# A Hough-transform block on eight cores: the 3x3 convolution as sixteen 32x32 tiles from one padded image, in place of shifted copies

## The chip, the cores and the metric

The kernel runs on the 8 cores of one Trainium2 chip. Each core gets the whole batch of 8 images, rotated so that its own image stands first, computes all batch statistics for itself, and writes the result of its own image alone. No core waits for another. The metric is the device time in microseconds of the slowest core; smaller is better. TensorE is called PE below, VectorE DVE, ScalarE ACT, GpSimd POOL and SyncE SP.

## What is computed

Everything is float32. `x` has the shape (8, 128, 32, 32). Cut to what matters:

```python
y = conv1x1(x, W_to, b_to)                      # 128 -> 32 channels
total = maximum(vote.sum(axis=0), 1)            # vote: 1024 pixels x (89 rho x 30 theta), a 0/1 matrix times 8
ht = einsum('bcp,pq->bcq', relu(y), vote) / total
z = relu(batchnorm(conv(ht, W_filt 9x1 along rho)))
iht = einsum('bcq,pq->bcp', z, vote) / 32       # back to 32x32
h2 = conv3x3(concat([y, iht]), W_cat)           # 64 -> 32 channels
x = batchnorm(x + conv1x1(h2, W_from))          # statistics over the whole batch
# second block, own image: Haar transform, 1x1 fusion, spatial and channel gates, projection, inverse Haar, + x
```

## The kernel before

**Layout.** The 32 work channels of 4 images fill 128 partitions, so 8 images make two groups g; partition 32j+c is channel c of image 4g+j. PE takes float32 products in two passes (each such matmul is two records in the trace) or, with operands split into a rounded high part and a low part (`rT`, `ht4`, `zT`, `h2`), in fp32r products of one pass each; high times high, and the low parts added.

**Stages.** `project_in` (L551) makes y, 32 of 128 columns of the array a matmul, four images side by side at `tile_position=(0, 32j)`. `transposes_r` turns relu(y), `hough(c)` (L590) multiplies it by the kept part of the vote matrix in four chunks c (one for each rho residue), both groups in each. The votes come in eight halves (`load_votes`), behind all eight images on SP's queue, and are rounded to fp32r by ACT and DVE (`round_votes`). `vote_totals` (L605) sums the votes, DVE makes `total` of it (L1170 to L1173). The Hough result is evicted to `ht` and moved by 16 DMAs (`move`, on SP) so that the rho residue becomes the partition group (`htm`), then normalized by DVE and POOL (`ht_norm`, L343). The rho convolution (L661) is 9 matmuls for each image, 72 in all. Batch statistics of z follow on DVE, with two tiny PE products (L672); ACT normalizes (L963). `transposes` (L685) and `back` (L703) bring z back to pixels in three windows for each group, 16 products each. The result goes into `pad` again (L875).

**The 3x3 convolution.** `conv3` (L612) has 96 rows: three copies of the image, each moved by one line (dy), so that only dx is left to loop over. The copies are SBUF to SBUF DMAs, `shift_y` for y (9 of 272 KB, three on SP, six on POOL, and three more copied by ACT, `y_same`) and `shift` for iht (24 of 136 KB, 16 on SP, 8 on POOL). Each call issues four matmuls, one for each image of a group, in the array's four column tiles; 24 calls in all, 12 for each of the two inputs. The y half is spread by hand: before the rho convolution, between the statistics, between the transposes.

**The tail.** `h2` is evicted with a high and a low part (ACT, DVE, POOL), and `project_h2` (L802) multiplies it by a block form of W_from, three fp32r products of full height for each of 16 half images. DVE adds x and bias and sums (L1313, 512 columns each), ACT squares (L1043). Then the norm, `keep_clock` (L560: matmuls whose result is not used), the second block (L822 to L852), and the output from two queues (L456, L1086).

**The looks.** Every vote outside the kept part must be zero and every kept vote exact in the rounded form. 15 pieces of 520 KB (`rest`) are loaded into 8 buffers and looked at, 10 by ACT (L886), 5 by DVE (L1246); POOL reduces the findings, and PE, ACT and DVE each read a flag (`flag_of`, L328) and branch over a slow general version (PE at L727). In the kernel before this branch stands between `back` and the iht half of the convolution, and the loads of late pieces and the shifts wait for looks.

## Time and profile before

| | us |
|---|---|
| median of 3 runs | 157.81 (156.75 to 158.38) |
| profiled execution, its own time | 158.31 |
| its span, core 1, the slowest | 156.5 |
| spans of the eight cores | 150.2 to 156.5 |
| PE / DVE / ACT / POOL busy | 120.8 / 72.3 / 69.0 / 31.9 |
| DMA, whole kernel | 29.38 MB, mean 188 GB/s |
| read from HBM | 21.35 MB |

A time is that of the slowest core; the profile is one execution, and 1.8 us of its time lie outside its span. An engine's share is a mean over stages that have different limits, so the stages are read one by one.

### The profile page before, as it was taken

To read this page: it belongs to the slowest core of one execution; us is meant where nothing else is said; L and a number is where in the kernel's file an instruction comes from. 1 tells how busy PE (TensorE), PEld (TensorE's weight loads), DVE (VectorE), ACT (ScalarE), POOL (GpSimd) and SP (SyncE) were. 2 spreads that over 40 slices of the span, in tenths; PEclk is the share of its full clock that TensorE was granted. 3 is DMA by queue.
4 is the path that set the end of the run, shared out by engine and by line. 5 is a ranking of instruction groups with operands and counts; after the bars stand their busy time and mean duration, and the time that the engine had idled before them with its cause. 6 is when DMAs were issued, how large, how long until landed. Compare 5 with 4: busy or idle time off the path is not lost.

```text
span 156.5 us, 2015 instructions; the slowest of 8 cores (150.2 to 156.5 us)
## 1 busy us (share of the span) xinstructions
PE 120.8 (77%) x727; PEld 79.2 (51%) x727; DVE 72.3 (46%) x152; ACT 69.0 (44%) x131; POOL 31.9 (20%) x62
## 2 busy tenths in 40 slices
PE   0199999998059999989975889600999999999820
PEld 0012449997012499825854768400226538887610
DVE  0041569677005987752537361301017458932281
ACT  0030647599001278779416570301015579872140
POOL 6100005400004700000000040150523003047083
PEclk9999999999655999999997799995579999999995
DMA  4899999999989988899999989999930000000003
GB/s 29 249 336 293 338 332 325 224 219 214 214 209 211 226 220 352 181 227 223 217 332 350 336 257 213 241 239 214 253 85 8 0 0 0 0 6 0 0 0 134
DMA packets 9603, 29.38 MB, mean 188 GB/s; under 512 B 1893, under 2 KB 3277, under 8 KB 9229
## 3 DMA queue, kind: packets, MB, share of 16 engines
q1 hardware_dynamic: 8581, 26.28, 62.3%
q0 software_dynamic: 864, 2.79, 8.3%
q8 instruction: 8, 0.13, 0.4%
q10 hardware_dynamic: 144, 0.13, 0.2%
q14 instruction: 6, 0.05, 0.1%
HBM read 21.35 MB, written 0.52 MB: 140 GB/s over the span
## 4 chain that ended last, share of the span: by engine, by line
PE 44%; DMA 32%; SPq 6%; ACT 5%; issue 4%; POOL 4%; DVE 2%; POOLq 0%; ACTq 0%
PE bank L612 14%; DMA late_piece<-rest 12%; DMA img_y<-pad 10%; PE bank L661 8%; PE bank L802 8%; DMA X<-x 6%; PE bank L551 6%; DMA img_i<-pad 5%; PE bank L560 4%; SPq L332 4%; POOL img_y L337 2%; ACT late_piece L886 1%; SPq L414 1%; PE bank L822 1%; PE bank L837 1%
## 5 line engine op out<-in xcount | busy, mean ns | idle before, releaser
L703 PE MATMUL bank<-tiles,zT 120*128 120x512 f32 (+2 forms) x96 | 20.5, 372 | 1.2 <-DVE zT L1241 1.2
L612 PE MATMUL bank<-img_i,w 96*32 96x512 f32 x96 | 13.8, 728 | 9.1 <-issue 9.1
L703 PEld LDWEIGHTS bank<-tiles,zT 120*128 120x128 f32 x96 | 16.6, 201 | 5.1 <-DVE zT L1241 1.5
L612 PE MATMUL bank<-img_y,w 96*32 96x512 f32 x96 | 14.1, 724 | 6.3 <-DMA img_y<-pad 6.3
L551 PE MATMUL bank<-X,wto 128*32 128x512 f32 x32 | 12.6, 684 | 7.7 <-DMA X<-x 7.7
L590 PE MATMUL bank<-ring,rT 128*128 128x180 f32 (+4 forms) x128 | 14.8, 276 | 0.0
L590 PEld LDWEIGHTS bank<-ring,rT 128*128 128x128 f32 x128 | 14.5, 191 | 0.2 <-issue 0.2
L1043 ACT ACTIVATE devs<-X,small 128x512 f32<-128x512 f32 x16 | 11.4, 711 | 3.5 <-DVE X L1313 1.9
L612 PEld LDWEIGHTS bank<-img_i,w 96*32 96x32 f32 x96 | 3.5, 129 | 17.7 <-issue 17.7
L661 PEld LDWEIGHTS bank<-ht,w_rho_r 128*128 128x128 f32 x72 | 12.0, 188 | 0.9 <-issue 0.8
L1313 DVE SCALAR_TENSOR_TENSOR X<-bank,vec,X 128x512 f32<-128x512 f32 x16 | 11.2, 748 | 2.4 <-PE bank L802 2.4
L661 PE MATMUL bank<-ht,w_rho_r 128*128 128x360 f32 (+1 forms) x72 | 12.3, 331 | 0.0
L332 POOL DMA_DIRECT2D img_i<-pad x8 | 4.2, 528 | 39.8 <-ACT pad L875 39.8
L802 PE MATMUL bank<-h,wfrom_r 128*128 128x512 f32 x48 | 12.0, 401 | 0.0
L802 PEld LDWEIGHTS bank<-h,wfrom_r 128*128 128x128 f32 x48 | 8.8, 188 | 4.4 <-issue 2.5
L551 PEld LDWEIGHTS bank<-X,wto 128*32 128x32 f32 x32 | 2.9, 121 | 15.6 <-issue 12.6
L858 ACT ACTIVATE ht<-htm 128x360 fp32r<-128x360 f32 x8 | 3.9, 498 | 14.4 <-DVE htm L343 14.4
L612 PEld LDWEIGHTS bank<-img_y,w 96*32 96x32 f32 x96 | 3.2, 128 | 13.2 <-issue 13.2
L886 ACT ACTIVATE late_piece<-late_piece 128x1040 f32<-128x1040 f32 x8 | 8.5, 1066 | 2.9 <-DMA late_piece<-rest 2.9
L343 POOL TENSOR_TENSOR htm<-htm,total 128x360 f32<-128x360 f32 x4 | 4.9, 1238 | 19.9 <-DMA htm<-ht 19.9
L560 PE MATMUL bank<-h,wfrom_r 128*128 128x512 f32 x31 | 8.8, 413 | 0.0
L343 DVE TENSOR_TENSOR htm<-htm,total 128x360 f32<-128x360 f32 x4 | 3.5, 904 | 9.8 <-DMA htm<-ht 9.8
(163 smaller groups left out, 177.1 us busy)
## 6 DMA issues: line engine op xcount, KB each, us to landing
late_piece<-rest SPq DMA_DIRECT2D x11, 520.0 KB, 12.3
X<-x SPq DMA_DIRECT2D x8, 512.0 KB, 11.2
img_i<-pad SPq DMA_DIRECT2D x16, 136.0 KB, 7.2
back_piece<-rest SPq DMA_DIRECT2D x4, 520.0 KB, 15.3
tiles_in<-votet SPq DMA_DIRECT2D x1, 1920.0 KB, 13.3
img_y<-pad POOLq DMA_DIRECT2D x6, 272.0 KB, 10.3
raw<-votec SPq DMA_DIRECT2D x4, 360.0 KB, 15.4
htm<-ht SPq DMA_DIRECT2D x16, 90.0 KB, 4.1
```

Source lines behind the costliest of these rows:

```text
L332: return queue.dma_start(image[CW * dy:CW * dy + CW, J * g + j, :, :].rearrange("p r c -> p (r c)"), pad[CW * j:CW * j + CW, g, dy:dy + HH ...
L343: ops.tensor_tensor(htm[:, b, :], htm[:, b, :], total[:, 0:SEG], ALU.mult).then_inc(sem(done), 1)
L551: mm = nc.tensor.matmul(bank[2 * g + h][CW * j:CW * j + CW, :], wto[:, :], X[:, J * g + j, 512 * h:512 * h + 512], start=True, stop=True, ...
L560: nc.tensor.matmul(o, weights, data, start=True, stop=True)
L590: mm = nc.tensor.matmul(bank[o + g][:, cols[k]], rT[:, l, k, g, :], votes_of(ring, c, k), start=(k == 0 and l == 0), stop=(k == KP - 1 and ...
L612: mm = nc.tensor.matmul(bank[6 - 2 * g + h][CW * j:CW * j + CW, :], w3[:, part, dx, :], img[0:3 * CW, J * g + j, 16 * h:16 * h + 16, dx:dx ...
L661: mm = nc.tensor.matmul(bank[b % 4][:, c0:c0 + n], w_rho_r[:, wl, s, :], ht4[:, hl, b, ZSEG - n:ZSEG], start=first, stop=(s == 2 and hl == 1))
L703: mm = nc.tensor.matmul(bank[banks + r][:, a * BR * BC:b * BR * BC], zT[0:WROWS, g, n, l, t, :, :].rearrange("p j c -> p (j c)"), tiles[0: ...
L802: mm = nc.tensor.matmul(bank[i % 4][:, :], wfrom_r[:, wl, j, :], h2[:, hl, g, h, :], start=(n == 0), stop=(n == 2))
L886: nc.scalar.activation(pieces[SLOTS[i]][:, :], pieces[SLOTS[i]][:, :], ACT.Abs, accum_out=rest[:, NCH + i:NCH + i + 1]).then_inc(sem("rest ...
L1043: nc.scalar.activation(devs[:, i % 2, :], X[:, J * (t // 2) + j, 512 * (t % 2):512 * (t % 2) + 512], ACT.Square, bias=small[:, 20:21], acc ...
L1313: V.scalar_tensor_tensor(v, bank[i % 4][:, :], vec[:, V_BFROM:V_BFROM + 1], v, ALU.add, ALU.add, accum_out=vsum[:, i:i + 1]).then_inc(sem( ...
```

## The change

- The shifted copies go. `conv_step` takes one of nine taps of both groups at once from one padded image (`pad`, and `pad_i` for iht) with 16 matmuls, each on one 32x32 tile of the array: the row tile is the image j of a group, the column tile q is group and half image. Image j writes to bank 4+j. The 16 are issued image by image: all four column tiles of a row tile, then the next row tile. 9 steps for y, 9 for iht.
- The same for the way from `ht` to `htm`: `spread` does it with 16 identity products on 32x32 tiles, and DVE normalizes straight from PSUM. POOL normalizes nothing.
- The images of group 1 are loaded behind the votes; the Hough product runs a whole group at a time, and the rho convolution of group 0 comes before group 1 is projected, transposed and multiplied.
- The product back issues its low parts row half by row half; one of the four results goes to `pad_i` by DVE.
- The last projection is `wfrom` (32 rows) on four row tiles, plain float32; h2 has no low part. DVE and ACT take whole images (1024 columns over two banks), 8 instead of 16.
- The looks: ACT looks at 7 pieces, DVE at 8 in four pairs, one `scalar_tensor_tensor` for a pair; each of the four looks at the votes reads two halves at once. One look of ACT stands in the statistics, three and three DVE ones in the way back, the others behind `iht_to_pad`. The flag is read, and the three engines branch, at the end, behind the output; the slow version then repeats the tail (`tail(1)`).
- `keep_clock` groups are set anew: four of 384 columns before the first projection, some between stages, 11 instead of 20 before the second block.

The core of the diff:

```diff
+Y_BANKS, RT_BANKS = (0, 1), (4, 5, 2, 3)
+HOUGH_BANKS = ((2, 3, 4, 5), (4, 5, 0, 1))
+TOTAL_BANK, ZAGG_BANK = 6, 0
+Z_BANKS = (7, 6, 7, 6, 6, 7, 2, 3)
+SLOTS = (0, 1, 2, 5, 3, 4, 6, 7, 8, 9, 0, 1, 2, 5, 3)
+ACT_LOOKS = (0, 1, 2, 5, 10, 11, 14)
+DVE_LOOKS = ((3, 4), (6, 7), (8, 9), (12, 13))
+NLOOK = len(ACT_LOOKS) + len(DVE_LOOKS)
+LOOKS_STATS = 1
+BACK_LOOKS = (1, 1, 1)
+DVE_BACK_LOOKS = (1, 1, 5)
+Y_FIRST, Y_STATS, Y_LAST, Y_BACK = 1, (1, 1), 1, (2, 1, 1)
...
+            for b in range(J, B):
+                sp.dma_start(X[:, b, :], ins["x"][b]).then_inc(sem(f"x_in{b}"), 16)
+            sp.dma_start(w3[:, :, :, :], ins["w3"]).then_inc(sem("w3_in"), 16)
+            sp.dma_start(wfrom[:, :], ins["wfrom_t"]).then_inc(sem("wfrom_in"), 16)
+            for c in range(NCH):
+                for half in range(2):
+                    wait_rounded(sp, c, half)
+            sp.wait_ge(sem("looked"), NCH)
             load_tiles(0)
+            for i in range(4):
+                load_piece(i)
+            sp.wait_ge(sem("rT_ps"), 4)
+            load_piece(4)
+            load_piece(5)
+            sp.wait_ge(sem("hough_ps"), G * NCH)
             load_tiles(1)
             load_tiles(2)
+            sp.wait_ge(sem("z_ps"), B)
+            for i in range(6, NPIECE):
+                load_piece(i)
...
-            def shift_iht(g):
-                sp.wait_ge(sem("iht_sb"), 2 * g + 2)
-                for j, dy in copies[:SP_COPIES[g]]:
-                    shift(sp, img_i, g, j, dy).then_inc(sem(f"iht_img{g}_sp"), 16)
...
+            def hough(g, t):
+                if g and t == 0:
+                    pe.wait_ge(sem("ht_norm"), J)
+                if g and t == 2:
+                    pe.wait_ge(sem("y_sb"), 4)
+                for l in range(2):
+                    if l or t >= 2:
+                        pe.wait_ge(sem("rT_lo"), 2 * g + 2)
+                    for k in range(KP):
+                        if l == 0 and k % KH == 0:
+                            pe.wait_ge(sem("rT_hi"), 2 * g + 1 + k // KH)
+                        if g == 0 and l == 0 and k % KH == 0:
+                            wait_rounded(pe, t, k // KH)
+                        a, b = KEPT[t][k]
+                        mm = nc.tensor.matmul(bank[HOUGH_BANKS[g][t]][:, a * NTH:b * NTH], rT[:, l, k, g, :], votes_of(ring, t, k),
+                                              start=(k == 0 and l == 0), stop=(k == KP - 1 and l == 1),
+                                              skip_group_check=True)
+                mm.then_inc(sem("hough_ps"), 1)
+            def spread(g):
+                pe.wait_ge(sem("ht_act"), 2 * g + 2)
+                pe.wait_ge(sem("ht_dve"), 2 * g + 2)
+                for j in range(J):
+                    for t in range(RB):
+                        mm = nc.tensor.matmul(bank[HOUGH_BANKS[g][j]][CW * t:CW * t + CW, 0:SEG],
+                                              ident[CW * j:CW * j + CW, CW * j:CW * j + CW], ht[CW * j:CW * j + CW, t, :],
+                                              start=True, stop=True, tile_position=(CW * j, CW * t), skip_group_check=True)
+                    mm.then_inc(sem("spread_ps"), 1)
...
-            def conv3(part, img, g, h, dx):
-                for j in range(J):
-                    mm = nc.tensor.matmul(bank[6 - 2 * g + h][CW * j:CW * j + CW, :], w3[:, part, dx, :],
-                                          img[0:3 * CW, J * g + j, 16 * h:16 * h + 16, dx:dx + WW],
-                                          start=(part == 0 and dx == 0), stop=(part == 1 and dx == 2),
-                                          tile_position=(0, CW * j))
-                return mm
-            for j in range(J):
-                project_in(0, [j])
-                keep_clock(WARM_START[j], bank[7][0:CW, :], wto[:, :], X[:, 0, 0:512])
-            pe.wait_ge(sem("ident_ok"), 1)
-            transposes_r(0)
-            project_in(1)
-            transposes_r(1)
-            hough(0)
-            pe.wait_ge(sem("y_sb"), 4)
-            hough(1)
-            hough(2)
-            vote_totals()
-            hough(3)
-            def conv3_y(g, steps=range(6)):
-                for n in steps:
-                    conv3(0, img_y, g, n // 3, n % 3)
-            pe.wait_ge(sem("w3_in"), 16)
-            pe.wait_ge(sem("y_img_sp"), 16 * SP_Y_COPIES)
-            pe.wait_ge(sem("y_img_pool"), 16 * (len(y_copies) - SP_Y_COPIES))
-            pe.wait_ge(sem("y_same"), 3)
+            def conv_step(part, image, tap):
+                dy, dx = tap // 3, tap % 3
+                for n in range(NQT * J):
+                    j, q = n // NQT, n % NQT
+                    g, h = q // 2, q % 2
+                    mm = nc.tensor.matmul(bank[4 + j][CW * q:CW * q + CW, :], w3[CW * j:CW * j + CW, part, tap, :],
+                                          image[CW * j:CW * j + CW, g, HP * h + dy:HP * h + dy + HP, dx:dx + WW],
+                                          start=(part == 0 and tap == 0), stop=(part == 1 and tap == 8),
+                                          tile_position=(CW * j, CW * q), skip_group_check=True)
+                return mm
+            keep_clock(WARM_START, bank[TOTAL_BANK][:, 0:TOTCOLS], ones[:, :], ones[:, 0:1].to_broadcast([128, TOTCOLS]))
+            pe.wait_ge(sem("wto_in"), 16)
+            project_in(0, [(j, h) for j in range(J) for h in range(2)])
+            warm_ones = lambda n: keep_clock(n, bank[7][:, 0:256], ones[:, :], ones[:, 0:1].to_broadcast([128, 256]))
+            warm_ones(WARM_RT)
+            for t in range(RB):
+                hough(0, t)
+            vote_totals()
+            spread(0)
+            warm_ones(WARM_SPREAD[0])
+            pe.wait_ge(sem("w_rho_r"), 2)
+            rho_conv(0)
+            rho_conv(1)
+            project_in(1, [(j, h) for h in range(2) for j in range(J)])
+            rho_conv(2)
+            pe.wait_ge(sem("ht_norm"), 2)
+            transposes_r(1)
+            rho_conv(3)
+            for t in range(RB):
+                hough(1, t)
+            spread(1)
+            pe.wait_ge(sem("z_sb"), 3)
+            warm_ones(WARM_SPREAD[1])
+            for b in range(J, B):
+                rho_conv(b)
+            def conv_y(n):
+                for _ in range(n):
+                    conv_step(0, pad, next(y_steps))
...
-            conv3_y(1, [3, 4])
-            keep_clock(WARM_BACK, bank[1][:, 0:SEG], rT[:, 0, 0, 0, :], w_rho_r[:, 0, :, :].rearrange("p s m -> p (s m)")[:, 0:SEG])
...
-            conv3_y(1, [5])
+            conv_y(Y_BACK[0])
...
+            conv_y(Y_BACK[1])
             pe.wait_ge(sem("zT_lo"), 2 * NWIN)
             for n in range(NWIN):
                 back(1, n, 2)
+            conv_y(Y_BACK[2] + 1)
+            pe.wait_ge(sem("iht_sb"), 3)
+            pe.wait_ge(sem("iht_dve"), 1)
+            for tap in range(9):
+                mm = conv_step(1, pad_i, tap)
+            mm.then_inc(sem("h2_ps"), 1)
+            pe.wait_ge(sem("wfrom_in"), 16)
...
+                for j in range(J):
+                    o = 4 * (j % 2)
+                    if j == 1:
+                        pe.wait_ge(sem("h2_act"), due("h2_act", 2, run))
+                        pe.wait_ge(sem("h2_dve"), due("h2_dve", 2, run))
+                    if j >= 2:
+                        pe.wait_ge(sem("v_sb"), due("v_sb", 2 * j - 3, run))
+                        warm(WARM_V)
+                        pe.wait_ge(sem("v_sb"), due("v_sb", 2 * j - 2, run))
+                    for q in range(NQT):
+                        mm = nc.tensor.matmul(bank[o + q][:, :], wfrom[CW * q:CW * q + CW, :], h2[CW * q:CW * q + CW, j, :],
+                                              start=True, stop=True, tile_position=(CW * q, 0))
+                    mm.then_inc(sem("yy_ps"), 1)
+                o = 0
+                pe.wait_ge(sem("fus_ok"), 4)
+                pe.wait_ge(sem("v_sb"), due("v_sb", B, run))
+                warm(WARM_NORM)
...
-            def project_h2(t):
-                g, h = t // 2, t % 2
-                pe.wait_ge(sem("h2_hi"), t + 1)
-                for j in range(J):
-                    i = J * t + j
-                    if i >= 4:
-                        pe.wait_ge(sem("v_sb"), i - 3)
-                    for n, (wl, hl) in enumerate([(0, 0), (1, 0), (0, 1)]):
-                        if hl and t < 3:
-                            pe.wait_ge(sem("h2_lo"), t + 1)
-                        elif hl:
-                            pe.wait_ge(sem("h2_lo_pool"), 1)
-                        mm = nc.tensor.matmul(bank[i % 4][:, :], wfrom_r[:, wl, j, :], h2[:, hl, g, h, :],
-                                              start=(n == 0), stop=(n == 2))
-                    mm.then_inc(sem("yy_ps"), 1)
-            conv3_iht(0)
...
+            look_at_pieces(len(ACT_LOOKS) - LOOKS_STATS - len(BACK_LOOKS))
+            def h2_act(j, run):
+                act.wait_ge(sem("h2_ps"), due("h2_ps", 1, run))
+                nc.scalar.activation(h2[:, j, :], bank[4 + j][:, :], ACT.Identity,
+                                     bias=vec[:, V_BCAT:V_BCAT + 1]).then_inc(sem("h2_act"), 1)
...
+            round_tiles(0)
+            for m in range(G * NWIN):
...
+            dve.wait_ge(sem("iht_ps"), 4)
+            iht_to_pad_dve(3)
+            for _ in range(len(DVE_LOOKS) - len(DVE_BACK_LOOKS)):
+                look_at_pieces()
...
+                for i in range(B):
+                    v = v_of(i).rearrange("p (h n) -> p h n", h=2)
+                    o = 4 * (i // 2 % 2) + 2 * (i % 2)
+                    dve.wait_ge(sem("yy_ps"), due("yy_ps", i // 2 + 1, run))
+                    V.scalar_tensor_tensor(v, psum[:, o:o + 2, :], vec[:, V_BFROM:V_BFROM + 1], v,
+                                           ALU.add, ALU.add, accum_out=vsum[:, i:i + 1]).then_inc(sem("v_sb"), 1)
...
```

## Rows read from the trace of the kernel before

**Rows 1.** The page's chain that ended last, by engine and by line.
```profile
PE 44%; DMA 32%; SPq 6%; ACT 5%; issue 4%; POOL 4%; DVE 2%; POOLq 0%; ACTq 0%
PE bank L612 14%; DMA late_piece<-rest 12%; DMA img_y<-pad 10%; PE bank L661 8%; PE bank L802 8%; DMA X<-x 6%; PE bank L551 6%; DMA img_i<-pad 5%; PE bank L560 4%; SPq L332 4%; POOL img_y L337 2%; ACT late_piece L886 1%; SPq L414 1%; PE bank L822 1%; PE bank L837 1%
```

**Rows 2.** The same chain in order of time: start, length, what.
```profile
28.62 15.88 DMA img_y<-pad
...
53.72 12.28 PE bank L661 x72
...
69.56 18.12 DMA late_piece<-rest
...
97.92 7.44 DMA img_i<-pad
105.36 3.92 issue
```

**Rows 3.** Stretches: us, PE, PEld, DVE, ACT, POOL busy, TensorE clock, DMA share, GB/s.
```profile
16.00:25.00 9.00, 8.66 (x51) 4.75 (x51) 5.82 (x10) 5.46 (x9) 0.50 (x1) 1.00 1.00 336
...
100.00:109.00 9.00, 0.20 (x2) 0.00 (x0) 0.86 (x2) 1.81 (x3) 2.68 (x5) 0.78 1.05 227
109.00:115.00 6.00, 5.71 (x28) 1.61 (x32) 0.00 (x0) 0.30 (x1) 3.38 (x8) 0.50 0.96 226
```

**Rows 4.** TensorE's branch over the fallback, line 727: ns min/median/max, start.
```profile
L727 PEldq COMPARE_BRANCH  x1: 7768/7768/7768, 101.4 to 101.4; - x1
```

**Rows 5.** Order of time, 17 to 38 us: start, length, engine, line, instructions.
```profile
17.35 0.60 ACT L858 ACTIVATE rT<-bank 128x512 fp32r<-128x512 f32 x1 [0.20 <-PE bank L566]
20.86 0.80 ACT L858 ACTIVATE ring<-raw 128x720 fp32r<-128x720 f32 x1 [2.33 <-DMA raw<-votec]
22.89 10.98 PE L590 MATMUL bank<-ring,rT 128*128 128x240 f32 x96
30.64 0.78 ACT L858 ACTIVATE ring<-raw 128x690 fp32r<-128x690 f32 x1 [0.22 <-DMA raw<-votec]
36.05 0.57 DVE L1170 STREAM_TRANSPOSE totalT<-bank 128x384 f32<-128x384 f32 x1
37.13 0.58 DVE L1173 STREAM_TRANSPOSE total<-tot_col 128x384 f32<-128x384 f32 x1
```

**Rows 6.** Order of time, TensorE and ScalarE, 69 to 124 us; idle time before in brackets.
```profile
69.21 1.93 PE L612 MATMUL bank<-img_y,w 96*32 96x512 f32 x16
70.46 1.48 ACT L963 ACTIVATE z<-z,small 128x480 f32<-128x480 f32 x2 [0.75 <-DVE small L1235]
73.56 3.99 PE L703 MATMUL bank<-tiles,zT 120*128 120x512 f32 x16
77.39 1.04 PE L685 MATMUL bank<-ident,z 128*120 128x128 f32 x8
78.19 2.99 PE L703 MATMUL bank<-tiles,zT 120*128 120x128 f32 x16
90.72 9.48 PE L703 MATMUL bank<-tiles,zT 120*128 120x512 f32 x48 [1.21 <-DVE zT L1241]
120.48 2.78 PE L612 MATMUL bank<-img_i,w 96*32 96x512 f32 x24
120.94 0.13 PEld L612 LDWEIGHTS bank<-img_i,w 96*32 96x32 f32 x4 [0.30 <-issue]
```

**Rows 7.** Order of time, from the projection back to the end.
```profile
120.54 0.75 DVE L1313 SCALAR_TENSOR_TENSOR X<-bank,vec,X 128x512 f32<-128x512 f32 x1
134.79 0.75 DVE L1313 SCALAR_TENSOR_TENSOR X<-bank,vec,X 128x512 f32<-128x512 f32 x1
139.26 1.96 PE L822 MATMUL bank<-X,fus 128*128 128x128 f32 x16
142.16 1.89 PE L837 MATMUL bank<-sa,maps 128*128 128x256 f32 x8
154.03 0.37 ACTq L1086 DMA_DIRECT2D out<-res  x1
```

More of the change, by code:

```diff
@@ L301, in hough_haar_program @@
         assert lb[0] <= r_z
-        bank = [ctx.enter_context(nc.psum_tensor(f"bank{i}", [128, 512], F32)) for i in range(8)]
+        psum = ctx.enter_context(nc.psum_tensor("psum", [128, 8, 512], F32))
+        bank = [psum[:, i, :] for i in range(8)]
         sems = {}
@@ L726, in _ @@
+            tail(0)
             flag = flag_of(pe)
             with pe.If(flag != 0):
[L729 to L731 removed]
                 for i, (r, rows) in enumerate(ANY_CHUNKS):
@@ L825, in _ @@
-            for q in range(2):
-                keep_clock(WARM_L1[q], bank[7][:, :], wfrom_r[:, 0, 0, :], h2[:, 0, 0, 0, :])
-                pe.wait_ge(sem("fused_sb"), q + 1)
-                half = fused[:, 128 * q:128 * q + 128]
-                nc.tensor.matmul(bank[SUM_BANKS[q]][:, 0:1], half, ones[:, 0:1], start=True, stop=True).then_inc(sem("sums_ps"), 1)
-                nc.tensor.transpose(bank[1 + q][:, 0:128], half, ident[:, :]).then_inc(sem("fusedT_ps"), 1)
-            pe.wait_ge(sem("sa_ok"), 1)
@@ L850, in _ @@
-            pe.wait_ge(sem("chout"), 1)
-            for k in range(4):
-                nc.tensor.matmul(bank[(5 + k) % 8][:, 0:NP2], proj[:, k, :], chout[:, :], start=True, stop=True) \
-                    .then_inc(sem("band_ps"), 1)
+                for tap in range(9):
+                    conv_step(0, pad, tap)
+                pe.wait_ge(sem("any_pad"), 4)
+                for tap in range(9):
+                    mm = conv_step(1, pad_i, tap)
+                mm.then_inc(sem("h2_ps"), 1)
@@ L899, in _ @@
+            round_votes(*ROUND_ACT[0])
             rT_hi(0)
             rT_hi(1)
+            y_to_pad(0)
             y_to_pad(1)
-            round_votes(*ROUND_ACT[0])
+            round_votes(*ROUND_ACT[1])
+            ht_act(0, 0)
+            for c, half in ROUND_ACT[2:]:
+                round_votes(c, half)
+            ht_act(0, 2)
+            act.wait_ge(sem("w_rho_in"), 16)
+            copy(w_rho_r[:, 0, :, :], w_rho[:, :, :]).then_inc(sem("w_rho_r"), 1)
+            for b in range(3):
+                ht4_hi(b)
@@ new lines, in _ @@
+            relu_y(0)
+            relu_y(1)
+            round_votes(*ROUND_DVE[0])
+            rT_lo(0)
+            rT_lo(1)
+            for c, half in ROUND_DVE[1:]:
+                round_votes(c, half)
+            look(0)
+            ht_dve(0, 1)
+            for c in range(1, NCH):
+                look(c)
+            ht_dve(0, 3)
+            dve.wait_ge(sem("w_rho_r"), 1)
+            V.tensor_tensor(w_rho_r[:, 1, :, :], w_rho[:, :, :], w_rho_r[:, 0, :, :].bitcast(F32),
+                            ALU.subtract).then_inc(sem("w_rho_r"), 1)
@@ new lines, in _ @@
+            ht_norm(0)
+            ht_norm(1)
+            ht4_lo(0)
+            ht_norm(2)
+            ht4_lo(1)
+            ht_norm(3)
+            ht4_lo(2)
+            ht4_lo(3)
+            relu_y(2)
+            relu_y(3)
+            z_stats(0)
+            rT_lo(2)
+            rT_lo(3)
+            for b in range(1, J):
+                z_stats(b)
+            ht_dve(1, 1)
+            ht_dve(1, 3)
+            ht_norm(J)
+            for b in range(J + 1, B):
+                ht_norm(b)
+                ht4_lo(b - 1)
```

879 lines of the change are left out of this document (376 added, 503 removed).

## The prediction, made before the changed kernel ran

> **What bounds the kernel now.** I read the chain that ended last first [rows 1]. PE holds 44% of the span and DMA 32%: neither is the bound alone, they take turns. In order of time [rows 2] three waits for data stand out. PE waits for the last shifted copy of y, which lands at 28.62 + 15.88 = 44.5. The chain then runs through late pieces of the look until 87.7. The last shifted copy of iht's first group lands at 105.36. Here a fourth thing shows: PE's branch over the slow version takes 7.77 us, from 101.36 to 109.12 [rows 4], so 3.9 us of the chain is "issue" after the copy has landed. In 100 to 109 PE is busy for 0.20 us of 9 while the DMA engines are full at only 227 GB/s; plain loads reached 336 GB/s in 16 to 25 [rows 3]. So the small SBUF to SBUF copies cost the kernel twice: PE waits for them, and they slow the loads beside them. After about 115 PE and DVE alternate without DMA.
>
> **The change part by part**, in the profiled execution's own time (core 1). The sum goes stage by stage, each at what is late in it.
>
> *To the first Hough product.* Images 0 to 3 come first as before, so the second high copy of group 0 is done at 17.35 + 0.60 = 17.95 [rows 5]. Before, the first product waited until 22.89 for its votes, since these stood behind all 8 images. Now 4 images of 0.52 MB, 2.1 MB, move behind them: 6.2 us at 336 GB/s. ACT read the first half at 20.86 and the last at 30.64; they come to 14.7 and to 24.4, or earlier, as no y copies stand between them now [rows 5]. PE needs the last half after three and a half of its four chunks, near 24.5. This just fits. The product is 64 instructions for one group; 96 took 10.98, so 0.114 each, 7.3: **25.3**.
>
> *Turn to the rho convolution.* Totals 0.9, then DVE's chain 36.05 to 37.71 = 1.7, then one normalization and one high copy, about 0.5 each: first rho product near **28.9**. `spread` (16 tiles, 360 columns) and warm matmuls lie beside DVE's chain. Before, with 16 DMAs for this turn and the y copies, the rho products began at 53.72 [rows 2].
>
> *Rho, group 1, rho.* PE is the bound: 72 rho products 12.28 [rows 2]; `project_in(1)` 8 matmuls in four column tiles, 1.8; 8 transposes 1.3; 64 Hough products 7.3; and one more turn (evict 0.5, spread 0.7, normalize 0.5, high copy 0.5) 2.4. Together 25.1: rho ends at **54.0**, against 66.0. Images 4 to 7 are in by about 30 and needed at 32. `normalize` starts 70.46 - 66.0 = 4.5 later [rows 2, 6]: the chain of DVE and two tiny products is unchanged, the y steps fill its gaps: **58.5**.
>
> *The way back.* The second and third window of tiles, 2.6 MB, are loaded from the end of group 1's Hough products (about 45.5) on and are in by 54 at 336 GB/s, before they are wanted. First transposes 1.0 after the normalization starts; products 4.0 + 3.0 + 2.8 (a third of 9.48 is 3.16, the last window is the smallest) + 9.5 = 19.3 [rows 6]; six groups of transposes at 0.52 [rows 6], 3.1; five of the nine y steps stand here.
>
> *One step of 16 tiles* is the number that decides. With four column tiles 16 records take 1.93 and 24 take 2.78 [rows 6]: 8 records, that is four matmuls, cost 0.85 us. A full-width record of 256 columns takes about 0.21 (8 in 1.89) [rows 7], so one of 512 takes 0.43, and four matmuls in two passes each at 0.85 means that the four tiles run wholly side by side. The new step has 16 such matmuls. If all tiles run side by side it costs 0.86; if the four row tiles take turns, 3.43. The trace shows column tiles only. I take 0.86, since the step needs one matmul record each 27 ns, and it reads each partition four times at once, as the column tiles do now. 18 steps of 0.86 are 15.5, where 24 calls cost 20.4.
>
> Five steps in the way back are 4.3: 58.5 + 1.0 + 19.3 + 3.1 + 4.3 = **86.2**. The last looks, the evictions to `pad_i` and the remaining pieces lie beside the last two y steps and the nine iht steps. These are 7.7: **93.9**. Before, `conv3` of iht only began at 109.3 and at half clock [rows 3, 6].
>
> The Trainium skill, TensorE: Matmul & The Clock Gate, Part 3, says that a weight load overlaps running matmuls only if it goes to another row group. By that rule the four loads of one image would wait for that image's matmuls. The trace speaks against it for column tiles: four loads of 0.13 and then 0.30 without one repeat at the matmuls' own 0.43 [rows 6]. The same page gives a gain of 10.6 for 16 tiles; an estimate by it is 0.86 x 16 / 10.6 = 1.3 a step and a sum 6 us higher.
>
> *The last projection.* Eviction 0.8 and the first four matmuls 0.95; then DVE is the bound with 8 instructions of 1024 columns. One of 512 takes 0.75 and repeats at 0.7; two of them bound the new one at 1.4 from above, I take 1.25 (one fixed part saved), 10.2 with the small one behind the first: **105.9**. From the last eviction's end to the second block's first product 135.54 to 139.26 = 3.7, and from there to the end 156.5 - 139.26 = 17.2 [rows 7], unchanged instructions: **126.8**.
>
> *The flag at the end.* ACT issues its output 2.5 us before the end [rows 7], and must now load the flag and branch. What the branch costs without a full DMA no row shows: nothing beyond the output's own landing, or up to 7.8. I take 1.0. For the extra switches between 32x32 tiles and the full array, a few tenths each, and for hand-overs I add 1.2. Span **129**; with the 1.8 outside it 130.8, forecast **131**. The profiled execution was 0.5 above the median, which is inside my rounding.
>
> **The rivals.**
> - *Steps partly side by side.* Weight loads or issue take part of each step. A load of 0.11 exposed in each of two passes makes 1.07; half the row tiles at a time makes 1.71. 14 steps are exposed (9 of iht, 5 in the way back): +3 to +12, so 134 to 143. For: twice the loads for each column of work. Against: the load rhythm above.
> - *The deliveries set the pace.* At 227 GB/s instead of 336 images 4 to 7 land 3 to 5 us late and the tile windows hold the way back: 134 to 139. Against: the copies that stood beside the slow stretches are gone.
> - *The branch costs its 7.8 at the end,* behind the output's issue: about +6, 137.
> - *Slower: row tiles take turns.* Each step costs 3.43. 18 steps are 61.7 instead of 15.5, of which 3 hide in the statistics: +43; the last projection, four row tiles of full width, takes 3.4 for each 2.5 of DVE, +5: 179. It decides from about 2.4 us a step, where the gain is spent. For: no row shows two row tiles at once. Against: each has its own rows, own bank and own weights. The Trainium skill, TensorEngine Tiling (Array Packing), Key Properties, says that the tiles run in parallel, which if true rules this out; here no row tests it.
> - *The change does not do what it says:* three ACT looks and a DVE one stand between `iht_to_pad` and the h2 eviction. They cost 3.5 us beside 7.7 of convolution, and the nine late pieces (4.8 MB, from 54 on) are in by 70 to 76, wanted at 85. Even at 227 GB/s it holds.
>
> **How the numbers follow.** Forecast case, 126 to 136: 66%. Partly side by side: 17%. Deliveries: 5%. Branch: 5%. Row tiles in turns: 6%. A step near 2.4 us and no change: 1%. The first four are faster by over 1%, so 93, 1 and 6% (1% is about what a measurement of this kernel can tell from none). The range of 125 to 145 holds the forecast case and the dearer ones but for their edges; only the slower one is left out whole.
>
> **What would show it.** In the changed profile: the 32 matmul records of a `conv_step` in 0.86, and nine iht steps in 7.7; first Hough product at 18; rho ending near 54; no DMA but loads and the output, at about 22 MB; normalization of z at 58.5; the last DVE sum at 106; then 21 us to the end. I am wrong if iht's nine steps take over 12 us, if PE waits for votes or images for more than 2 us before 40, or if there is more than 3 us between the output's issue and the end.

## The result, and the profile after

The changed kernel takes 133.56 us (median of 4 runs, 132.08 to 136.94); the kernel before took 157.28 beside it. The ratio is 0.8415, with a 95% interval of 0.8342 to 0.8487. The forecast was 131 us, with a range of 125 to 145.

The profiled execution took 136.94, 1.7 of it outside its span. Its core 1 is 5 us behind the other seven, so I read it only where it says why, and core 0 for everything else:

```profile
core 0: 129.7 us, clock 0.989
core 1: 135.2 us, clock 0.981
core 2: 130.3 us, clock 0.994
core 3: 129.1 us, clock 0.990
```

The page of the changed kernel (core 1), busy tenths, granted clock and DMA in 40 slices:

```profile
PE   7969998979999799979994999999997697897900
...
PEclk9999999999999999999999689999999999999997
DMA  3899999999999999999999991000000000000004
GB/s 22 221 327 288 299 310 348 325 298 190 211 154 274 372 282 178 214 218 234 232 379 291 302 340 46 5 0 5 0 5 0 5 0 0 0 0 0 5 7 160
DMA packets 6485, 22.12 MB, mean 164 GB/s; under 512 B 1109, under 2 KB 1501, under 8 KB 6109
```

PE is busy 86% of the span, the stretch of 0.20 us in 9 is gone, the clock stays near full but for a dip of this core in slices 22 and 23, and the DMA is quiet from slice 25 (the first slice is 0) to the output. 22.12 MB are moved, as expected. But the rate is 154 to 211 GB/s in slices 9 to 11 and 178 to 234 in 15 to 19, while the windows of tiles are loaded, and no SBUF copies stand there any more.

The stages of core 0, where PE, DVE and DMA can be read side by side (windows):

```profile
core 0: us, PE busy (x) PEld busy (x) DVE busy (x) ACT busy (x) POOL busy (x), PEclk, DMA share, GB/s
14.00:44.00 30.00, 27.56 (x254) 23.59 (x254) 18.52 (x38) 14.35 (x26) 0.00 (x0) 1.00 1.01 281
44.00:86.00 42.00, 40.77 (x472) 29.90 (x478) 22.27 (x46) 18.87 (x34) 0.00 (x0) 1.00 0.80 239
86.00:98.00 12.00, 11.13 (x324) 7.06 (x325) 2.05 (x4) 3.60 (x8) 2.38 (x6) 1.00 0.01 3
98.00:110.00 12.00, 9.84 (x52) 4.56 (x45) 10.70 (x22) 9.67 (x16) 3.09 (x5) 1.00 0.00 1
```

From 14 to 98 PE is the bound at the full clock, up to about 25 with short waits for votes; from 98 DVE is. The convolution and the sums behind it, in core 0's timeline:

```profile
84.82 2.31 PE L608 MATMUL psum<-pad,w 32*32 32x512 f32 x62
...
86.78 9.91 PE L608 MATMUL psum<-pad_i,w 32*32 32x512 f32 x287
```
```profile
96.73 1.41 DVE L1256 TENSOR_SCALAR h<-psum,vec 128x512 f32<-128x512 f32 x2 [9.95 <-PE psum L608]
98.76 1.28 DVE L1268 SCALAR_TENSOR_TENSOR X<-psum,vec,X 128x1024 f32<-128x1024 f32 x1 [0.62 <-PE psum L738]
...
100.15 1.28 DVE L1268 SCALAR_TENSOR_TENSOR X<-psum,vec,X 128x1024 f32<-128x1024 f32 x1
101.35 1.28 DVE L1268 SCALAR_TENSOR_TENSOR X<-psum,vec,X 128x1024 f32<-128x1024 f32 x1
```

A record is one pass of one matmul, so a step of 16 matmuls is 32 records. The nine steps of iht take 9.54 us from the start of the first record to the start of the last, on every core, and a step 1.04. Before, 8 records took 0.85 [rows 6]; now 32 take 1.04. The sum is 1.28 and repeats at 1.20, where one of half the size took 0.75 [rows 7].

The milestones, predicted and as the traces have them (the middle of the seven even cores, from their records):

| | predicted | seven cores | core 1 |
|---|---|---|---|
| first Hough product | 18.0 | 15.4 | 16.1 |
| Hough products of group 0 end | 25.3 | 25 | 25.6 |
| first rho product | 28.9 | 28.9 | 29.5 |
| rho ends | 54.0 | 54.2 | 55.3 |
| normalization of z | 58.5 | 58.8 | 59.8 |
| iht's convolution begins | 86.2 | 86.4 | 92.0 |
| its nine steps | 7.7 | 9.54 | 9.54 |
| last sum ends | 105.9 | 108.4 | 114.1 |
| span ends | 129 | 129.7 | 135.2 |

What core 1 lost, in its own timeline, DVE and PE between 68 and 76, and its tile loads (KB each, us from issue to landing):

```profile
69.88 1.50 DVE L1143 CAST tiles_later<-tiles_later_in 120x2560 fp32r<-120x2560 f32 x1 [3.60 <-DMA tiles_later_in<-votet]
71.28 1.23 DVE L1153 SCALAR_TENSOR_TENSOR raw_piece<-raw_piece,image_piece 128x1040 uint32<-128x1040 uint32 x1
...
72.44 1.24 DVE L1153 SCALAR_TENSOR_TENSOR back_piece<-back_piece,back_piece 128x1040 uint32<-128x1040 uint32 x1
...
73.61 1.28 DVE L1233 TENSOR_TENSOR zT<-psum,zT 120x512 fp32r<-120x512 f32 x2
...
74.44 1.29 PE L670 MATMUL psum<-ident,z 128*120 128x128 f32 x8 [1.86 <-DVE zT L1233]
```
```profile
tiles_first_in<-votet SPq DMA_DIRECT2D x1, 1920.0 KB, 21.4
...
tiles_later_in<-votet SPq DMA_DIRECT2D x1, 1320.0 KB, 17.7
tiles_later_in<-votet SPq DMA_DIRECT2D x1, 1200.0 KB, 23.1
```

The third window of tiles lands at 69.9 (61.8 to 65.6 on the others). DVE waits 3.6 us for it, with two looks and the low parts of zT queued behind; PE then waits 1.9 us for the low parts, and its clock is at half for 3.4 us from 75.5 on. I had the windows in by 54.

The end: ACT issues its output at 132.47, SP's wait for it is over at 134.8, and the span ends at 135.2. That is 2.7, for 2.5 before [rows 7]; on the other cores it is 2.7 to 2.9, for 2.3 to 2.5. PE's branch (126.5 to 130.4) lies beside the last additions (its line, duration in ns, start):

```profile
L790 PEldq COMPARE_BRANCH  x1: 3914/3914/3914, 126.5 to 126.5; - x1
```

### The profile page after: what moved, and what is told of

Same layout as the page of the kernel before. It is cut to its first block, busy times and chain, and to the rows that moved or that the text cites. A ratio compares the mean times of both kernels' runs of the same rounds, so it can differ in the third digit from the quotient of the medians.

```text
span 135.2 us, 2813 instructions; the slowest of 8 cores (129.1 to 135.2 us)
## 1 busy us (share of the span) xinstructions
PE 116.0 (86%) x1177; PEld 79.5 (59%) x1177; DVE 64.4 (48%) x146; ACT 55.0 (41%) x101; POOL 18.4 (14%) x47
## 2 busy tenths in 40 slices
DMA packets 6485, 22.12 MB, mean 164 GB/s; under 512 B 1109, under 2 KB 1501, under 8 KB 6109
## 4 chain that ended last, share of the span: by engine, by line
PE 41%; DMA 28%; issue 7%; DVE 7%; ACT 5%; SPq 5%; POOL 3%; POOLq 1%; DVEq 0%
DMA tiles_later_in<-votet 17%; DMA raw<-votec 11%; PE psum L684 10%; PE psum L608 10%; PE psum L555 7%; PE psum L597 5%; SPq L407 3%; ACT devs L983 3%; PE psum L520 2%; PE psum L529 2%; PE psum L754 2%; PE psum L769 1%; SPq L411 1%; POOL lifted L373 1%; DVE X L1268 1%
## 5 line engine op out<-in xcount | busy, mean ns | idle before, releaser
L555 PE MATMUL psum<-ring,rT 128*128 128x180 f32 (+4 forms) x128 | 16.0, 279 | 0.8 <-ACT ring L848 0.5
L555 PEld LDWEIGHTS psum<-ring,rT 128*128 128x128 f32 x128 | 15.1, 191 | 1.6 <-issue 1.2
L597 PE MATMUL psum<-ht,w_rho_r 128*128 128x360 f32 (+1 forms) x72 | 13.1, 334 | 0.8 <-ACT ht L848 0.7
L597 PEld LDWEIGHTS psum<-ht,w_rho_r 128*128 128x128 f32 x72 | 11.9, 188 | 2.4 <-issue 2.0
L684 PE MATMUL psum<-tiles_later,zT 120*128 120x512 f32 (+2 forms) x64 | 13.2, 366 | 0.0
L529 PE MATMUL psum<-rT 128*128 128x512 f32 x37 | 11.5, 426 | 1.5 <-DVE X L1268 1.3
L684 PEld LDWEIGHTS psum<-tiles_later,zT 120*128 120x128 f32 x64 | 11.1, 213 | 1.7
L608 PE MATMUL psum<-pad,w 32*32 32x512 f32 x288 | 10.7, 599 | 0.6 <-issue 0.6
L608 PE MATMUL psum<-pad_i,w 32*32 32x512 f32 x288 | 10.1, 596 | 0.0
L1268 DVE SCALAR_TENSOR_TENSOR X<-psum,vec,X 128x1024 f32<-128x1024 f32 x8 | 9.8, 1279 | 0.6 <-PE psum L738 0.6
## 6 DMA issues: line engine op xcount, KB each, us to landing
tiles_later_in<-votet SPq DMA_DIRECT2D x1, 1200.0 KB, 23.1
```

Source lines behind the costliest of these rows:

```text
L529: nc.tensor.matmul(o, weights, data, start=True, stop=True)
L555: mm = nc.tensor.matmul(bank[HOUGH_BANKS[g][t]][:, a * NTH:b * NTH], rT[:, l, k, g, :], votes_of(ring, t, k), start=(k == 0 and l == 0), s ...
L597: mm = nc.tensor.matmul(o[:, c0:c0 + n], w_rho_r[:, wl, s, :], ht4[:, hl, b, ZSEG - n:ZSEG], start=first, stop=(s == 2 and hl == 1))
L608: mm = nc.tensor.matmul(bank[4 + j][CW * q:CW * q + CW, :], w3[CW * j:CW * j + CW, part, tap, :], image[CW * j:CW * j + CW, g, HP * h + dy ...
L684: return nc.tensor.matmul(bank[banks + r][:, a * BR * BC:b * BR * BC], zT[0:WROWS, g, n, l, t, :, :].rearrange("p j c -> p (j c)"), tiles_ ...
L1268: V.scalar_tensor_tensor(v, psum[:, o:o + 2, :], vec[:, V_BFROM:V_BFROM + 1], v, ALU.add, ALU.add, accum_out=vsum[:, i:i + 1]).then_inc(se ...
```

## The experiments

Twelve kernels ran. Where no interval is given there is a median only.

**The step of 16 tiles.** It was the number that decided, and it came out 0.18 us longer than forecast. First the order within a step, which is also half of the change's description:

```diff
-                    j, q = n // NQT, n % NQT
+                    j, q = n % J, n // J
```

> The changed kernel, but the 16 tiles of a convolution step are issued column tile by column tile: four records in a row go to four row tiles instead of to one. Theory A (every tile loses about 0.09 us in each of its two passes, whatever the order): a step stays at 1.04 us, nine steps at 9.5, the time within 1% of the changed kernel, 132 to 135 us. Theory B (the order of issue makes the loss, since four loads and four matmuls in a row belong to one row tile): a step falls to 0.86 to 0.95 and the time by 1.3 to 2.5 us, or it rises over 1.1 and the time by as much for 14 exposed steps.

133.9 us. The timeline of its core 1 shows the same two rows as above, 9.91 us for 287 records:

```profile
84.37 2.32 PE L608 MATMUL psum<-pad,w 32*32 32x512 f32 x62
...
86.32 9.91 PE L608 MATMUL psum<-pad_i,w 32*32 32x512 f32 x287
```

Theory B falls: image by image or column tile by column tile is the same to 0.01 us. Next the number of columns:

```diff
+                rows = HP if (part, tap) in ((0, 0), (1, 8)) else 4
-  image[..., HP * h + dy:HP * h + dy + HP, dx:dx + WW]
+  image[..., HP * h + dy:HP * h + dy + rows, dx:dx + WW]
```

> The changed kernel, with 128 columns instead of 512 in each matmul of the convolution steps but the first of y and the last of iht (three quarters of the pixels of 16 taps are left out). By column tile or by image made no difference: a step took 1.04 both ways. Theory A (0.09 us lost per pass and tile, whatever the columns): a step takes 2 x (0.107 + 0.09) = 0.39, or 32 records at 16.7 ns = 0.53 if issue binds: 13 exposed steps save 6.6 to 8.5, about 126 us. Theory C (the loss grows with the columns, as four row tiles read at once): 0.53 by issue, 127 us. Theory D (each record costs 0.033 us of issue and streaming hides behind it): a step stays at 1.04 and the time near 133.5.

130.04 us, ratio 0.8264 (0.8189 to 0.8339). Core 3, the convolutions of iht:

```profile
88.78 2.75 PE L609 MATMUL psum<-pad_i,w 32*32 32x128 f32 x194
92.67 2.11 PE L609 MATMUL psum<-pad_i,w 32*32 32x128 f32 x94 [1.15 <-issue]
```

The first six steps take 2.46 us in the records, 0.41 each. A quarter of the columns takes 0.63 off each step, and 384 columns in two passes of 0.43 x 3/4 are 0.64: the streaming part scales, and some 0.2 of loss stays. D falls (a step is far under 1.04), C falls (the loss does not shrink to a quarter, and 0.53 as a floor of issue is passed), A is near. The time came down by less than the steps did. 1.2 to 1.8 us go into a new gap, "issue" on PE. On every core a load of 16 KB of instructions begins 0.4 to 1.1 us ahead of this gap and takes 0.9 to 1.5, so PE most likely waited for its instructions. And with the y steps shorter PE is idle for 1.9 to 2.2 us in the statistics instead of 0.5, its clock falls there for 3.4 or 6.8 us, and its mean is 0.94 to 0.98. Then the number of tiles:

```diff
+                images = J if (part, tap) in ((0, 0), (1, 8)) else 2
-                for n in range(NQT * J):
+                for n in range(NQT * images):
```

> The changed kernel, with 2 of the 4 row tiles (images) in each convolution step but the first of y and the last of iht: 8 matmuls instead of 16, the other two images are left out. Theory A (all 16 tiles run side by side and each loses the same per pass): a step of 8 tiles still takes 1.04 and the time stays at 133.5. Theory C (the 0.18 over 0.86 comes from row tiles beside each other): between, about 0.92 a step, 13 exposed steps save 1.6: 132. Theory E (row tiles take turns in part, or issue binds): 0.52 a step, 6.8 us less, 126.7.

The timeline of its core 0, the nine steps, eight of them of 8 tiles:

```profile
86.96 8.20 PE L609 MATMUL psum<-pad_i,w 32*32 32x512 f32 x160
```

Six of the steps of 8 tiles take 5.16 us in the records: 0.86 each, the predicted step. So two row tiles side by side cost nothing, and Theory A as I had it (every tile loses the same) falls, like E. The time was 135.6 (ratio 0.8550, 0.8428 to 0.8672). That is not below the whole work, and the middle core's span is 131.6 for 129.5: the clock fell to half in 3 of 40 slices, and iht's convolution began at 90 to 92.6 on seven cores instead of 86.4. The clock of the page's core, then two y steps and the first products back of core 1, and the same products of core 0, which kept the clock:

```profile
PEclk9968999999999999985556999999999999999995
```
```profile
61.88 3.67 PE L609 MATMUL psum<-pad,w 32*32 32x512 f32 x32
65.48 5.36 PE L685 MATMUL psum<-tiles_first,zT 120*128 120x512 f32 x16
```
```profile
63.81 3.92 PE L685 MATMUL psum<-tiles_first,zT 120*128 120x512 f32 x16
```

On the seven cores the clock fell between 58 and 60, in the statistics or just behind them, for 10.2 us (13.7 on one). PE was hardly more idle there than in the changed kernel: 0.5 to 0.7 us from the last rho product to the first transposes, for 0.5. What differs is that 8 tiles work in a step instead of 16. So counting PE's idle time does not tell here whether the clock holds.

The last one takes three row tiles, in iht's steps alone:

```diff
+                images = 3 if part == 1 and tap < 8 else J
```

> The changed kernel, with 3 of the 4 row tiles in the first eight steps of iht's convolution: 12 matmuls instead of 16, the fourth image is left out there. Two row tiles took 0.86 a step, four take 1.04. Theory W (PE's queue holds only so many instructions ahead: in the records of the changed kernel 14 tiles start a step together and the last two 0.2 us later; 12 tiles fit): 0.86 a step as with 8 tiles, the nine steps 8.1 us from first to last record instead of 9.5, 131.5 to 133. Theory R (each further row tile beside the first ones slows all): about 0.95 a step, nine steps 8.8, 132.5 to 133.5.

Timeline of its core 0:

```profile
87.77 8.58 PE L609 MATMUL psum<-pad_i,w 32*32 32x512 f32 x223
```

First to last record are 8.21 us, and from the third step on each takes 0.86. Theory W's 8.1 holds, R's 8.8 does not. 8 and 12 tiles cost 0.86, and 16 cost 1.04 in both orders. The records of core 0 of the changed kernel point the same way: 14 records start within 0.2 us, and a pair stands some 0.2 us apart from them. So I take it that 12 to 14 tiles are under way at once; an estimate from 0.86 is then 0.86 x 16/13.5 = 1.02. What is full these runs don't tell, and the limit does not explain the step with 128 columns: by it that would take a quarter of 1.02, 0.26, and it took 0.41. That part stays open. The Trainium skill, TensorE: Matmul & The Clock Gate, Part 2, gives PE a window of 64 instructions in which loads are pulled ahead; a step of 16 tiles has 64 (load and matmul, two passes), one of 12 has 48, so the runs agree with a limit of instructions of that size, and as well with one counted by tiles. The nine steps are 1.3 us shorter on every core, but the middle core's span fell by 0.4 only, and the time, 133.58 (0.8406, 0.8341 to 0.8471), shows nothing of it, since the slowest of 8 cores was 2 to 4 us behind the middle. In its trace the late cores 1 and 2 had waited for votes, with the clock at half for 6.8 us from 24 or 25 on.

**The tile loads.** 4.44 MB come in three transfers:

```diff
-                sp.dma_start(tiles_of(0, a, b), ins["votet"][:, a:b]).then_inc(...)
+                for c in range(a, b, 1024):
+                    e = min(c + 1024, b)
+                    sp.dma_start(tiles_of(0, c, e), ins["votet"][:, c:e]).then_inc(...)
```

> The three windows of tiles are loaded in pieces of at most 1024 columns (4096 B to a row) instead of in one transfer each (16384, 11264 and 10240 B to a row). Theory P (long rows are what slows these transfers: packets of 16384 B took 1200 to 1320 ns, 13 B/ns, those of 4096 B 190 to 200, 21 B/ns): the second and third window are in about 5 us sooner, no core waits for them, the slowest core comes down to the other seven: 131 to 132.5 us, 1 to 2 below the changed kernel. Rival Q (the memory is shared by 8 cores and gives no more): the windows land when they did, 133 to 134 us.

The page's DMA issues (count, KB each, median us to landing):

```profile
tiles_first_in<-votet SPq DMA_DIRECT2D x4, 480.0 KB, 10.0
tiles_later_in<-votet SPq DMA_DIRECT2D x4, 480.0 KB, 8.6
```

The third window is in 13.0 to 14.5 us behind the issue of its first part, for 16.1 to 23.1 as one transfer, and so at 59.0 to 62.0. On all eight cores DVE goes from one window to the next in its own 2.1 us, without a wait. The Trainium skill, DMA: Bandwidth & Descriptors, SWDGE vs HWDGE vs iDMA, prefers packets of at most 4096 B, in its table of the transfers that GpSimd describes; these are issued by SP, and the landings point the same way. But row length is only part of it. From the packets, the second and third window move at 13.5 to 14.7 B/ns an engine in one transfer each and at 15.3 to 17.2 in parts, while the pieces of the look, with rows of 4160 B, move at 19 to 22 beside them. P is right on the transfers in kind (some 3.5 us sooner on the middle core, not 5), and wrong on the time: 133.73, ratio 0.8488 (0.8421 to 0.8556). The stall of core 1 was not what usually makes the slowest core; one run of this kernel still has a core at 132.7, with a clock of 0.966.

**The looks.**

```diff
-   nc.scalar.activation(pieces[SLOTS[i]][:, :], pieces[SLOTS[i]][:, :], ACT.Abs,
+   nc.scalar.activation(pieces[SLOTS[i]][:, 0:8], pieces[SLOTS[i]][:, 0:8], ACT.Abs,
-   one, two = (pieces[SLOTS[i]][:, :].bitcast(U32) for i in DVE_LOOKS[n])
+   one, two = (pieces[SLOTS[i]][:, 0:8].bitcast(U32) for i in DVE_LOOKS[n])
```

> All looks at the late pieces of the votes read 8 columns instead of whole pieces (the check of the rest of the votes is left out; loads and waits stay). If the looks lie beside other work, as the prediction has it: within 1% of the changed kernel, 132 to 134 us. If the two looks of DVE that stand between the rounding of the last window and zT_lo are on the path of the core that was late: up to 2.3 us less, 131 to 131.5, and the cores lie closer together.

133.5 us, ratio 0.8466 (0.8413 to 0.8519). The looks are hidden where they stand.

**PE's branch and the shifted copies, in the kernel before.** Where did 23.7 us go? These two waits ended next to each other [rows 2, 4], so they were taken out one by one and together.

```diff
-            flag = flag_of(pe)
-            with pe.If(flag != 0):
-                ...
+            pe.wait_ge(sem("checked_all"), 1)
```

> The kernel before, without PE's branch over the slow version (the slow version's matmuls are left out; the wait for the checks stays). The last shifted copy of iht's group 0 landed at 105.4 and the branch ended at 109.1 in its trace. Theory A (both run beside each other, the branch ends last): 3.9 us less at most, 153.5 to 155. Rival B (the branch is hidden on most cores, where it took 4.6 instead of 7.8): 156.5 to 158, no change.

154.61 us, 0.9807 (0.9726 to 0.9888): 3 less, within A. In the traces iht's convolution begins 3.3 us sooner in the mean of 8 cores.

```diff
-                for j, dy in copies[:SP_COPIES[g]]:
-                    shift(sp, img_i, g, j, dy).then_inc(sem(f"iht_img{g}_sp"), 16)
...
+                        mm = nc.tensor.matmul(bank[6 - 2 * g + h][CW * j:CW * j + CW, :], w3[:, 1, dx, :],
+                                              pad[0:3 * CW, g, 16 * h:16 * h + 16, dx:dx + WW], ...)
```

> The kernel before, without the 24 shifted copies of iht (its convolution reads pad itself, so it adds other rows than it should; the copies are left out). Theory A (the branch is the last wait anyway and costs its 7.8 by itself): group 0's convolution starts as late as before, 156 to 158. Rival B (the branch is slow because its code is loaded beside the copies): the branch falls to 4 to 5 us and the time by 3, 153.5 to 155.

154.26 us. The number is B's, the reason only in part: the branch takes 5.0 us in the mean of 8 cores for 5.8, and it begins 1.9 us sooner. 0.5 of that is the last piece to be looked at, which is in sooner; the rest is POOL, which reduces the findings 0.3 us behind DVE's last look and not 0.3 to 3.8, as it has no copies to issue. DVE's last look on core 1, before and here:

```profile
98.26 1.24 DVE L1246 TENSOR_REDUCE rest<-late_piece 128x1 f32<-128x1040 f32 x1 [3.87 <-DMA late_piece<-rest]
```
```profile
96.31 1.24 DVE L1241 TENSOR_REDUCE rest<-late_piece 128x1 f32<-128x1040 f32 x1 [0.72 <-DMA late_piece<-rest]
```

The convolution begins 2.8 us sooner in the mean. My Theory A (nothing gained) is refuted.

> The kernel before without both, the branch of PE and the shifted copies of iht. Group 0's convolution can start when the last look is checked, near 101.4 of the trace of before: 7.9 us less than before by that trace, 149 to 150.5, more than the two alone give together. If less than 6 us go, something else is late there (the looks or the evictions to pad).

149.84 us, 0.9433 (0.9308 to 0.9558): 7.6 less, as forecast, where the two alone give 2.9 and 3.2. The two waits do not hide each other much: the convolution begins 6.6 us sooner in the mean, where the two alone give 3.3 and 2.8. The rest is the clock. With both gone the 96 records of iht's convolution, with the projections between them, take 16.7 us instead of 19.2, at the full clock (1.00 on cores 0, 1 and 5) instead of 0.87 (core 0 before). With one of the two gone they still take 18.9 and 19.0.

**The same places, in the changed kernel.** The load order first:

```diff
-            for b in range(J):
+            for b in range(B):
                 sp.dma_start(X[:, b, :], ins["x"][b])...
```

> The changed kernel, but all 8 images are loaded ahead of the votes, as the kernel before did. Theory A (the order of the loads is what brought the first part forward): 2.1 MB at 336 GB/s stand ahead of the votes, so the first Hough products wait and end 5 to 6 us later (30.5 to 31.5 instead of 25), PE is the bound from there on, the time rises by the same, 138.5 to 140. Rival B (PE makes up for it further on, since group 1's images are then there sooner): less than 2 us more, 134 to 135.5.

143.71 us, 0.9088 (0.8997 to 0.9179). Windows and timeline of its core 0 (columns as above):

```profile
14.00:24.00 10.00, 4.30 (x21) 3.01 (x20) 3.54 (x6) 2.94 (x5) 0.00 (x0) 0.77 0.98 308
24.00:34.00 10.00, 10.00 (x49) 10.00 (x49) 4.44 (x10) 4.39 (x7) 0.00 (x0) 0.50 0.54 170
34.00:44.00 10.00, 10.00 (x102) 7.72 (x105) 6.35 (x14) 2.51 (x6) 0.00 (x0) 0.70 0.94 208
```
```profile
22.10 14.01 PE L552 MATMUL psum<-ring,rT 128*128 128x240 f32 x64 [5.48 <-ACT rT L845]
```

The first product starts 6.2 us later, as A has it. But PE had then been idle for 5.5 us, its clock is at half, and the 64 products take 14.0 us instead of some 10: the delay of 6 is 10 at the end. The clock was at half for 17 to 21 us on every core. A was right in kind and 4 short.

The flag, put back in front of iht's convolution (PE's block moved there, DVE's sum of the checks moved behind its last look):

> The changed kernel, but PE waits for all checks and takes its branch ahead of iht's convolution, as the kernel before did (the slow version, which does not run, then stands ahead of the part that it repeats). Theory A: the last looks end near 90.5, GpSimd's and VectorE's sums 1 us later, the branch costs 3.9 to 4.9 as at the end of the changed kernel: the convolution starts near 96 instead of 86.5, and its clock falls after the idle stretch: 9 to 11 us more, 142.5 to 145. Rival B (looks and branch hide behind each other as PE waits for the evictions anyway): 3 to 5 us more, 136.5 to 138.5.

143.37 us, 0.9090 (0.8992 to 0.9188), within A. Timeline of its core 2:

```profile
89.03 0.17 DVE L1254 TENSOR_REDUCE inexact<-inexact 128x1 f32<-128x15 f32 x1 [2.36 <-POOL inexact L492]
93.44 0.32 PEld L608 LDWEIGHTS psum<-pad_i,w 32*32 32x32 f32 x32 [7.29 <-issue]
93.47 4.44 PE L608 MATMUL psum<-pad_i,w 32*32 32x512 f32 x65 [6.42 <-issue]
```

PE's last y step ended at 87.1: 2.1 us for looks and sums, 4.2 for the reading of the flag and the branch with the DMA idle (the branch itself takes 3.4 to 3.8 on the 8 cores), and the first two or three steps at 1.5 to 1.7 instead of 1.04, at half clock. Last the warm matmuls:

```diff
-WARM_START, WARM_RT, WARM_SPREAD, WARM_V, ... = 4, 1, (3, 2), 3, ...
+WARM_START, WARM_RT, WARM_SPREAD, WARM_V, ... = 1, 0, (0, 0), 0, ...
```

> The changed kernel, with only one of its four first warm matmuls and none of those ahead of the first Hough product, behind the two spreads and between the last projection's steps (those at the normalization and later stay). Theory A (PE's own work of 86% keeps the clock): within 1% of the changed kernel, 132.5 to 135. Rival B (the clock falls in those gaps, as in the kernel before, whose granted clock was 0.92 against 0.99): the products behind them run at half clock for a while, 3 to 6 us more, 136.5 to 139.5.

139.29 us, Rival B. Windows of its core 1:

```profile
24.00:34.00 10.00, 7.78 (x86) 6.68 (x86) 5.83 (x13) 1.99 (x5) 0.00 (x0) 0.67 1.06 267
...
110.00:119.00 9.00, 6.27 (x20) 3.98 (x13) 6.09 (x19) 7.62 (x14) 1.36 (x2) 0.50 0.01 2
```

The clock falls behind the last projection (10.2 us at half on every core) and, for 3.4 us each, near 30 at the turn to the rho convolution and near 50 at that of group 1, on most cores. 5.7 us are lost.

## Why the prediction came out as it did

- **The turn, rho, the statistics: right**, each within 0.4 us in the middle of seven cores.
- **The Hough products of group 0: right at their end, and by luck.** I had them from 18.0 on, 7.3 us long. They start at 15.4 and take 9.6, as they wait in between for rounded votes and low parts of rT; those of group 1, whose votes are there, take the 7.3. That the last votes "just fit" was true only in the middle: on single cores of later runs group 0's products end at 26 to 28.2, and on three of these the clock is at half for 6.8 us from 24 or 25 on.
- **The way back: right in its sum.** It takes 27.6 for 27.7. Its five steps take 5.3 for 4.3, and its products and transposes 21.5 for 22.4 (core 7), so two errors cancel.
- **The step of 16 tiles: the term whose size missed.** "If all tiles run side by side it costs 0.86" counted on 16 in flight; 12 take 0.86, 16 take 1.04. "It needs one matmul record each 27 ns" asked for the rate of issue and not for how many can be under way. 14 exposed steps at 0.18 are 2.5 us, of which iht's nine show at the end of the convolution. The lower end of the rival "partly side by side" was 1.07: that rival has the better number, with another cause than its weight loads. The estimate by the Trainium skill, TensorE: Matmul & The Clock Gate, Part 3, was 1.3 a step; its rule that a load overlaps only with another row group is not borne out by the equal time of both orders. That row tiles run in parallel, as the Trainium skill, TensorEngine Tiling (Array Packing), Key Properties, has it, is shown by 0.86 for 8 and for 12 tiles, two and three row tiles, next to 0.85 for four column tiles before. "Row tiles take turns" is refuted. In PE time the tiles gained little: 18 steps of 1.04 are 18.7 us, and 24 calls were 20.4. What they do is to make the copies unnecessary.
- **The last projection: near.** 1.20 for 1.25 a sum; 2.6 instead of 1.75 between the start of the convolution's last record and the first sum.
- **The flag at the end: too dear.** I took 1.0, it costs 0.2 to 0.4; the branch lies beside the last additions. From the last sum to the end I had 23.1 with this and the 1.2 for hand-overs, and it takes 21.2. That gave back most of the 2.5 us that the last sum came late, so the span of 129 against 129.7 owes something to two errors of opposite sign.
- **"They slow the loads beside them": true, and small.** With the copies the last piece of the look takes 6.2 us from issue to landing in the mean of 8 cores (both kernels that have them), without them 4.9 and 4.7. The 227 GB/s were for the larger part the copies themselves (1.2 of the 2.0 MB in 100 to 109, at 14 B/ns an engine; the pieces' packets move at some 20). What the prediction had wrong is the conclusion that loads run at 336 GB/s once the copies are gone: the windows of tiles are slow by themselves, in part by their long rows. The third window came at 62 to 70, not by 54; PE did not notice on seven cores, since "before they are wanted" still held. The rival "deliveries" happened on one core of this execution.
- **The slowest core was no term of the sum.** I put 1.8 us on the span of one core. The slowest of 8 was 1.1 to 5.5 us behind the middle, and the median of 133.56 is 129.5 + 1.8 and 2.3 for that.
- **Where the 23.7 us came from:** undoing single parts costs 10.2 (load order), 9.8 (flag) and 5.7 (warm matmuls), and in the kernel before the copies and PE's branch together were worth 7.6. These overlap, as each also moves the clock, so they are not added up. The order of the 16 tiles is worth nothing, and the looks are hidden. Not tried alone: `spread` in place of the 16 moves, the copies of y (the first of the three waits of the prediction), and the merged sums of the tail.

## What to carry to other kernels

Take out two waits that end side by side one by one and together, and read where the work behind them begins: here 3.3, 2.8 and 6.6 us sooner, so they add up, and only both together also kept the clock. When a late input leaves PE idle, count the clock as well as the wait; a 6 us delay cost 10. Less work on PE can cost clock too: leaving out half of the convolution's tiles made the middle core slower. A span forecast from one core needs a term for the slowest of eight.

## What the hardware did that I had not expected

- 32x32 tiles in plain float32, 512 columns: 8 and 12 at once 0.86 us, 16 at once 1.04, whatever the order; with 128 columns 16 take 0.41, which a limit on tiles under way does not explain.
- Row length of a load: 1200 KB in rows of 10240 B 16.1 to 23.1 us from issue to landing, in parts of at most 4096 B 13.0 to 14.5 us from the first issue.
- The clock fell to half for 10.2 us on seven cores when 8 tiles worked in a step instead of 16, with PE's idle time the same within 0.2 us.
- PE's branch over a long block took 4.4 to 7.8 us in the kernel before, 3.3 to 3.9 in the changed one and 3.4 to 3.8 with the DMA idle, so most of it is not contention. Behind very dense short matmuls (0.41 a step) PE stood for 1.2 to 1.8 us beside a load of instructions; at 1.04 a step this did not happen.
